# A mixture-of-experts tail without a combine stage: gated rows added into the output by the scatter

## The edit

The combine stage and its DRAM table go. During the attention stage SyncE stores each graph's residual into the output, which gets 256 more rows for the rows of no token. The gates travel in two more columns of the scattered rows, and the token number is written there as an integer, so that the expert stage only copies it. ScalarE multiplies each result row by its gate as it leaves PSUM, and GpSimd's scatter adds the row to the output in DRAM. A table says for each block how far the stores of the block before it must have come: all of it where the block starts an expert or is a trash block, one round earlier (which asks almost nothing) elsewhere.

```diff
-FIRST, TOKEN = HID, HID + 1
-WIDE = HID + 2
+FIRST, TOKEN, GATE = HID, HID + 1, HID + 2
+WIDE = HID + 4
...
+        L(dve.tensor_tensor(fresh[:, 1:NB], m.number[0:1, 1:NB], m.number[0:1, 0:NB - 1], ALU.not_equal))
+        L(dve.tensor_scalar(trash[:, :], m.number[0:1, :], float(E), None, ALU.is_ge))
+        L(dve.tensor_tensor(fresh[:, 1:NB], fresh[:, 1:NB], trash[:, 1:NB], ALU.max))
+        L(dve.scalar_tensor_tensor(fresh[:, 1:NB], fresh[:, 1:NB], float(16 * SUB),
+                                   m.blocks[0:1, NB + 1:2 * NB], ALU.mult, ALU.add))
+        L(dve.tensor_copy(fresh[:, 0:1], m.blocks[0:1, NB:NB + 1]))
+        dve.tensor_scalar(m.wait_i[:, :], fresh[:, :], float(16 * SUB), None, ALU.max).then_inc(self.tab_ready, 1)
...
+        sp.dma_start(self.out_d[TOKENS:TOKENS + BLOCK, :].rearrange("(p s) c -> p s c", s=SUB),
+                     self.empty[:, :, 0:HID]).then_inc(self.ends, 16)
...
+                    if tail:
+
+                        wait_alone(sp, m, x1_ready, b)
+                        sp.dma_start(out_d[bass.ds((b - 1) * NODES, NODES), :].rearrange(
+                                         "(t p) c -> p t c", p=P),
+                                     m.x[:, bass.ds((b - 1) * TILES, TILES), :]).then_inc(x1_stored, 16)
...
                     wait_alone(pool, m, y_ready, j + 1 + 1)
-                    wait_alone(pool, m, dest_ready, j + 1)
                     for t in range(SUB):
                         pool.indirect_dma_start(
-                            outs_d[:, :], bass.IndirectOffsetOnAxis(ap=dest[:, q, t:t + 1], axis=0),
-                            yr[:, q, t, :], None).then_inc(y_out[q], 16)
-                every_block(step)(pool)
+                            out_d[:, :], bass.IndirectOffsetOnAxis(
+                                ap=dest[:, q, t:t + 1], axis=0),
+                            yr[:, q, t, :], None, compute_op=ALU.add).then_inc(y_out[q], 16)
...
+                    if isinstance(r, int):
+                        if j > 0:
+                            pool.wait_ge(y_out[q - 1], 16 * SUB)
+                    else:
+                        before = pool.value_load(m.wait_i[0:1, bass.ds(j, 1)], min_val=16 * SUB,
+                                                 max_val=16 * SUB * (NB // DEEP))
+                        wait_alone(pool, m, y_out[(q - 1) % DEEP], before)
...
-                    dve.tensor_scalar(second[:, q, :], xr[:, q, :, FIRST], m.number[:, bass.ds(j, 1)],
-                                      float(TOKENS), ALU.not_equal, ALU.mult).then_inc(off_ready, 1)
-                    dve.wait_ge(off_ready, j + 1)
-                    if q % 2:
...
+                    dve.tensor_copy(dest[:, q, :], xr[:, q, :, TOKEN].bitcast(U32))
+                    dve.scalar_tensor_tensor(as_first[:, q % 2, :], xr[:, q, :, FIRST],
+                                             m.number[:, bass.ds(j, 1)], xr[:, q, :, GATE],
+                                             ALU.is_equal, ALU.mult)
+                    dve.scalar_tensor_tensor(as_second[:, q % 2, :], xr[:, q, :, FIRST],
+                                             m.number[:, bass.ds(j, 1)], xr[:, q, :, GATE + 1],
+                                             ALU.not_equal, ALU.mult).then_inc(picked, 1)
+                    dve.wait_ge(picked, j + 1)
+                    dve.tensor_tensor(gate[:, q, :], as_first[:, q % 2, :], as_second[:, q % 2, :],
+                                      ALU.add).then_inc(gate_ready, 1)
...
-                        act.copy(yr[:, (q - 1) % DEEP, :, :],
-                                 Y[:, 0:SUB * HID].rearrange("p (s c) -> p s c", s=SUB)
-                                 ).then_inc(y_ready, 1)
+                        act.wait_ge(gate_ready, j)
+                        for t in range(SUB):
+                            last = act.activation(yr[:, (q - 1) % DEEP, t, :], Y[:, t * P:(t + 1) * P],
+                                                  ACT.Copy, scale=gate[:, (q - 1) % DEEP, t:t + 1])
+                        last.then_inc(y_ready, 1)
...
-def stage_combine(nc, m, outs_d, out_d):
```

More of the change, by code:

```diff
@@ L55 @@
 EARLY = 2
-FIRST, TOKEN = HID, HID + 1
-WIDE = HID + 2
+FIRST, TOKEN, GATE = HID, HID + 1, HID + 2
+WIDE = HID + 4
+U32 = mybir.dt.uint32
 CONSTANTS = 9
@@ L135, in place @@
     m.small = sb("small_constants", [P, 2 * EXPERTS + TILES])
-    m.blocks = sb("block_numbers", [P, N_BLOCKS])
-    m.gates = sb("gates", [P, GRAPHS * TILES, TOP])
+    m.blocks = sb("block_numbers", [P, 2 * N_BLOCKS])
     m.seen = sb("seen_before", [P, 2, EXPERTS])
@@ L145, in place @@
     m.src_i = sb("read_row", [1, N_BLOCKS], mybir.dt.uint32)
+    m.wait_i = sb("stored_before", [1, N_BLOCKS], mybir.dt.uint32)
     m.w13_loaded = [sem(f"w13_loaded{q}") for q in range(DEEP)]
@@ L426, with __init__ @@
 class Tables:
-    def __init__(self, nc, ctx, m, rows_d, w13_d, w2_d, ex):
+    def __init__(self, nc, ctx, m, rows_d, w13_d, w2_d, out_d, ex):
         def sb(name, shape, dt=F32):
@@ L434, in __init__ @@
         E, NB, I32 = EXPERTS, N_BLOCKS, mybir.dt.int32
-        self.m, self.rows_d, self.w13_d, self.w2_d = m, rows_d, w13_d, w2_d
+        self.m, self.rows_d, self.w13_d, self.w2_d, self.out_d = m, rows_d, w13_d, w2_d, out_d
         self.empty = sb("empty_rows", [P, SUB, WIDE])
@@ L447, in __init__ @@
         self.src_f = sb("read_row_f", [1, NB])
+        self.fresh, self.trash = sb("starts_expert", [1, NB]), sb("is_past_all", [1, NB])
         self.end_i = sb("end_row", [1, E], mybir.dt.uint32)
@@ L458, in empty_rows @@
         pool.memset(empty[:, :, FIRST:TOKEN], -1.0)
-        pool.tensor_scalar(empty[:, :, TOKEN], m.small[:, 2 * EXPERTS:2 * EXPERTS + SUB],
+        pool.memset(empty[:, :, GATE:WIDE], 0.0)
+        pool.tensor_scalar(empty[:, :, TOKEN].bitcast(U32), m.small[:, 2 * EXPERTS:2 * EXPERTS + SUB],
                            float(TOKENS), 1.0, ALU.add, ALU.mult).then_inc(self.e_ready, 1)
@@ L483, in vector @@
         L(dve.tensor_tensor(first_b[:, :], last_b[:, :], many[:, :], ALU.subtract))
-        nb = m.blocks[0:1, :].unsqueeze(2).to_broadcast([1, NB, E])
+        nb = m.blocks[0:1, 0:NB].unsqueeze(2).to_broadcast([1, NB, E])
         def per_expert(a):
             return a.unsqueeze(1).to_broadcast([1, NB, E])
-        L(dve.tensor_tensor(past[:, :, :], m.blocks[:, :].unsqueeze(2).to_broadcast([P, NB, E]),
+        L(dve.tensor_tensor(past[:, :, :], m.blocks[:, 0:NB].unsqueeze(2).to_broadcast([P, NB, E]),
                             last_b[:, :].unsqueeze(1).to_broadcast([P, NB, E]), ALU.is_ge))
@@ L492, in vector @@
         L(dve.tensor_scalar(spill[:, :], m.number[0:1, :], float(E), float(TRASH), ALU.is_ge, ALU.mult))
+        fresh, trash = self.fresh, self.trash
+        L(dve.tensor_tensor(fresh[:, 1:NB], m.number[0:1, 1:NB], m.number[0:1, 0:NB - 1], ALU.not_equal))
[5 more added lines that the diff above has]
+        dve.tensor_scalar(m.wait_i[:, :], fresh[:, :], float(16 * SUB), None, ALU.max).then_inc(self.tab_ready, 1)
         L(dve.tensor_scalar(m.number[:, :], m.number[:, :], float(E - 1), None, ALU.min))
@@ L515, in sync, with stage_attention @@
         to_empty(TRASH)
-        sp.wait_ge(self.tab_ready, 1)
+        sp.dma_start(self.out_d[TOKENS:TOKENS + BLOCK, :].rearrange("(p s) c -> p s c", s=SUB),
+                     self.empty[:, :, 0:HID]).then_inc(self.ends, 16)
+        sp.wait_ge(self.tab_ready, 2)
         for q in range(EARLY):
             w13_in(sp, self.m, self.w13_d, expert(sp, self.m, q), q)
-        sp.wait_ge(self.ends, 16 * (EXPERTS + 1))
-        sp.wait_ge(self.tab_ready, 2)
-def stage_attention(nc, m, adj_d, qk_d, rows_d, w13_d, w2_d):
+        sp.wait_ge(self.ends, 16 * (EXPERTS + 2))
+        sp.wait_ge(self.tab_ready, 3)
+def stage_attention(nc, m, adj_d, qk_d, rows_d, w13_d, w2_d, out_d):
     with ExitStack() as ctx:
@@ L592, in stage_attention @@
         at_psum, at_ready = sem("attended_turned"), sem("attended_T_ready")
-        wo_psum, x1_ready = sem("output_ready"), sem("x1_ready")
+        wo_psum, x1_ready, x1_stored = sem("output_ready"), sem("x1_ready"), sem("x1_stored")
         ST = [m.psum[:, 0, :], m.psum[:, 1, :]]
@@ L624, in every_window @@
             return walk
-        tables = Tables(nc, ctx, m, rows_d, w13_d, w2_d, ex)
+        tables = Tables(nc, ctx, m, rows_d, w13_d, w2_d, out_d, ex)
         with nc.Block() as block:
@@ L668, in body @@
                         load_shift(b + 1, v, 0)
+                    if tail:
[3 more added lines that the diff above has]
+                                     m.x[:, bass.ds((b - 1) * TILES, TILES), :]).then_inc(x1_stored, 16)
                 every_window(body)(sp)
                 tables.sync(sp)
+                sp.wait_ge(x1_stored, 16 * GRAPHS)
             @block.gpsimd
@@ L803, in _ @@
                 for u in (0, 1):
-                    dve.tensor_scalar_add(xn[:, u, :, TOKEN], m.small[:, 2 * EXPERTS:],
```

(68 more changed lines are left out.)

## What the kernel has to compute

```python
x = x + gnn(layernorm(x), adj)            # softmax(q k / 4 + log(adj + 1e-6)) v, 8 heads
flat = layernorm(x).reshape(-1, 128)
probs = softmax(flat @ router_w.T)
topk_probs, topk_idx = top_k(probs, 2)
topk_probs = topk_probs / (topk_probs.sum(-1) + 1e-9)
gates = einsum("nk,nke->ne", topk_probs, one_hot(topk_idx, 8))
h = silu(flat @ w1[e].T) * (flat @ w3[e].T)   # for each expert e, 341 wide
y[:, e] = h @ w2[e].T
out = x + einsum("ne,nec->nc", gates, y)
```

## Baseline

| quantity | value |
|---|---|
| median of 3 runs | 1183.84 us (1182.27 to 1185.36) |
| the profiled execution, its time | 1186.04 us |
| its span in the profile | 1183.8 us |
| TensorE busy | 984.7 us (83%) |
| VectorE busy | 847.9 us (72%) |
| ScalarE busy | 576.8 us (49%) |
| GpSimd busy | 713.3 us (60%) |
| software DMA queue (the indirect transfers) | 8704 packets, 17.97 MB |
| read from and written to DRAM | 107.02 MB and 35.93 MB |

### Its profile

One profiled execution on the slowest core, in us unless ns is written; L12 is line 12 of the kernel. 1 busy time (PEld: TensorE's weight loads), 2 busy tenths in 40 slices (PEclk: granted clock), 3 DMA queues, 4 the chain that ended last, 5 costly groups with the idle time before them and its releaser, 6 DMA issues. The chain is left out here.

```text
span 1183.8 us, 22101 instructions
## 1 busy us (share of the span) xinstructions
PE 984.7 (83%) x5858; PEld 601.9 (51%) x5858; DVE 847.9 (72%) x1915; ACT 576.8 (49%) x1101; POOL 713.3 (60%) x526
## 2 busy tenths in 40 slices
PE   4664899999999899998999989872699999999900
PEld 2332233444444444444444344331699999999900
DVE  7995866776866776687677667334589898999734
ACT  5333266665665665566566556630233333333324
POOL 4775065576776676677667667666155555555534
PEclk9997599999999998999999899975699999999955
DMA  4557312332232132223213221002577777777468
GB/s 130 167 158 213 94 49 69 90 82 76 60 104 72 52 91 77 67 76 100 74 46 98 76 66 49 17 19 83 174 216 222 218 217 219 215 224 218 147 183 251
DMA packets 111558, 143.73 MB, mean 121 GB/s; under 512 B 18208, under 2 KB 83616, under 8 KB 111520
## 3 DMA queue, kind: packets, MB, share of 16 engines
q1 hardware_dynamic: 102816, 125.31, 37.6%
q0 software_dynamic: 8704, 17.97, 4.3%
HBM read 107.02 MB, written 35.93 MB: 121 GB/s over the span
## 5 line engine op out<-in xcount | busy, mean ns | idle before, releaser
L684 POOL TENSOR_TENSOR weights<-weights,adj_T 128x1024 f32<-128x1024 f32 x128 | 299.8, 2362 | 204.7 <-ACT weights L767 204.7
L767 ACT ACTIVATE weights<-psum 128x512 f32<-128x512 f32 x512 | 291.5, 596 | 193.0 <-PE psum L1016 180.2
L937 DVE TENSOR_REDUCE minus_max<-psum 128x2 f32<-128x1024 f32 x256 | 305.9, 1214 | 74.2 <-PE psum L1029 74.0
L1185 POOL DMA_INDIRECT outs_by_choice<-block_out,row_of_result x144 | 157.8, 1096 | 143.1 <-DVE row_of_result L1235 53.5
L1016 PE MATMUL psum<-q_stack,k_stack 98*128 98x512 bf16 x512 | 187.4, 401 | 37.0 <-ACT weights L767 35.8
L1014 PE MATMUL psum<-log_adj_T,four_ident 128*128 128x512 f32 x512 | 194.9, 493 | 0.9 <-ACT weights L767 0.6
L1029 PE MATMUL psum<-k_stack,q_stack 96*128 96x512 bf16 x512 | 165.4, 407 | 23.1 <-ACT four_ident L756 13.6
L1290 PE MATMUL psum<-block_T_parts,w_parts 128*128 128x256 f32 x1296 | 177.6, 292 | 2.5 <-DVE block_T_parts L1212 2.5
L1290 PEld LDWEIGHTS psum<-block_T_parts,w_parts 128*128 128x128 f32 x1296 | 162.4, 194 | 11.6 <-DVE block_T_parts L1212 6.2
L693 POOL DMA_INDIRECT rows_by_expert<-xn,row_index x128 | 127.4, 995 | 35.0 <-issue 32.1
L981 PE MATMUL psum<-weights,v_pad 128*32 128x512 f32 x1024 | 137.4, 609 | 0.4 <-POOL weights L684 0.4
(11 more groups left out here) (140 smaller groups left out, 1184.5 us busy)
## 6 DMA issues: line engine op xcount, KB each, us to landing
w_block<-w SPq DMA_DIRECT2D x72, 384.0 KB, 3.4
adj_T<-adjT SPq DMA_DIRECT2D x16, 1024.0 KB, 5.7
w_block<-w SPq DMA_DIRECT2D x72, 192.0 KB, 2.6
qk_parts_dram<-qk_parts SPq DMA_DIRECT2D x16, 768.0 KB, 4.1
q_stack<-qk_parts_dram SPq DMA_DIRECT2D x192, 64.0 KB, 2.2
k_stack<-qk_parts_dram SPq DMA_DIRECT2D x192, 64.0 KB, 2.2
block_rows<-rows_by_expert SPq DMA_DIRECT2D x72, 130.0 KB
results_of_choices<-outs_by_choice SPq DMA_DIRECT2D x32, 256.0 KB, 4.2
```

The lines of the kernel that those rows point to most:

```text
L684: pool.tensor_tensor(ex[:, s % RING, :, :], ex[:, s % RING, :, :], adj[:, u, s % HALF // 2, :].unsqueeze(1).to_broadcast([P, 2, NODES]), A ...
L767: act.activation(ex[:, s % RING, h, :], ST[h], ACT.Exp, scale=DH ** -0.5).then_inc(exp_ready, 1)
L937: dve.tensor_reduce(mx[:, 2 * (1 - u) + g, col:col + 2], SM[s % 2], AX.X, ALU.max, negate=True).then_inc(max_done, 1)
L1185: pool.indirect_dma_start(outs_d[:, :], bass.IndirectOffsetOnAxis(ap=dest[:, q, t:t + 1], axis=0), yr[:, q, t, :], None).then_inc(y_out[q] ...
```

## A guess before measuring

The expert stage, its blocks starting every 3.89 us with TensorE always busy, was to set the end: 1133 us without the combine, plus 1 for small added operations and 8 for trash blocks, gives 1142 us, range 1130 to 1165.

## Timing with the edit

Run time went up by 1.1%.

The changed kernel took 1197.74 us (median of 4 runs, 1192.98 to 1200.85) beside 1184.6 us for the kernel before. The ratio is 1.0109, with a 95% interval of 1.007 to 1.0148: it is slower by about 1%. The combine stage is gone, as forecast, and yet TensorE starts the last block's first matmuls 46 us later than before: at 1164.58 us of the span (timeline of TensorE in the changed kernel), against 1118.34.

The account below looks back on a forecast made before the run.

Parts of the forecast that it names:

- The combine stage's 51 us come back: End of the program: without the combine stage it ends after the last scatters, 51.0 us earlier, at about 1133.
- The filling of the output and the added VectorE operations: Attention stage hides nearly all residual stores and token copies; a small transfer and six VectorE operations before experts add 1 us.
- GpSimd's two issues of 1101 ns and a register load are below 3.89 us a block: Expert stage: GpSimd's two issues of 1101 ns and a register load per block stay below the 3.89 us block pace.
- The waits of the first blocks and of each new expert are absorbed by four buffers: Expert stage: new waits at the first blocks and every new expert are absorbed by four buffers, adding nothing.
- The trash blocks at the end: End of the expert stage: about four trash blocks, each some 2 us over the pace, give 8 us.
- The rival that was named: Expert stage: adding scatter raises block pace from 3.89 to above 4.6 us, 58 us more, about 1200; chance of slower 0.07.

## Afterwards

### Why the prediction was wrong

The forecast was 1142 us, faster, and the kernel took 1197.74 us, slower than the 1184.6 us of the kernel before. The main cause: with adding issues GpSimd needs 3.88 us a block in the expert stage, as long as TensorE's 3.89, so the waits that the change puts between blocks, and the register load that serves them, are added to the end nearly in full: GpSimd's idle time ahead of blocks, beyond its usual 0.30 us, sums to 66 us. With the scatter written plainly and every wait kept, the kernel took 1136.14 us; with the adding kept and the new waits gone (four tables in place of one output), 1137.85 us. Either half alone, the adding or the waits, costs little; together they cost 60 us. The kernel with the plain scatter is the one that the forecast priced, and it came within 6 us of it.

- **The combine stage's 51 us come back: right.** Both of those kernels have no combine stage, and they ended 45 and 44 us below the 1181.39 us of the kernel before in the same runs. The filling of the output and the added VectorE operations stayed hidden, as forecast: with the plain scatter the last issue started at 1127.46 us of the span, against 1127.06 in the kernel before.
- **GpSimd's two issues of 1101 ns and a register load are below 3.89 us a block: the size was wrong, and this is the step that failed first.** The plain issue was taken for the adding one. The adding issue measured 1.64 us in the expert stage; with the gap of 0.30 us ahead of each, which stood in no term, that is 3.88 us a block, TensorE's pace to within a hundredth. In the forecast GpSimd had over a microsecond to spare per block; in fact it had none.
- **The waits of the first blocks and of each new expert are absorbed by four buffers: wrong, and it follows from the step before.** Buffers hold a delay only if the late engine can catch up. With plain issues GpSimd caught up: it waited 3.97 us at an expert's first block, at 881 us of the span, and TensorE was busy in all of the time from 845 to 1080 us. With adding issues the gaps of 12.0 us (first blocks, which the change makes wait for one another though they belong to one expert) and 23.2 us (seven new experts) stayed in the sum.
- **The trash blocks at the end (the last four, which hold no token) cost 8 us: right in size.** The idle time before the four was 9.2 us.
- **Nothing was set down for ordinary blocks: a term was missing.** They wait for no new landing, but the register for the new wait was loaded behind the older wait for the block two before, with 1.6 us from that landing to the issue. With the load moved ahead of that wait the kernel took 1178.67 us, 19.1 us less, and idle time there fell from 21.8 to 3.2 us.
- **The rival that was named** (GpSimd or the DMA engines slow the block pace above 4.6 us, about 1200 us) gave the right time, in part by luck. Its mechanism was half of it: from the first issue to the last block's were 4.81 us a block (845.23 to 1186.60, 71 blocks), but longer issues alone do not make that pace. In the kernel with four tables they ran at 3.98 us a block (844.71 to 1127.17), and with the DMA engines busy 0.95 of the time TensorE was still busy in 119.69 of 120 us.

That the waits themselves are needed is in the Trainium skill, "DMA: Bandwidth & Descriptors", section "Rules for kernel authors": an accumulating DMA reads its destination and writes it later, and a write of the same bytes in between is lost, so the next one has to wait for the earlier one's semaphore. No run here shows such a loss. In the changed kernel's trace the price is 3 to 5 us of GpSimd's idle time at each place where an expert begins.

What stays open: of the remaining 40.8 us between the kernel with the load moved (1178.67) and the one without new waits (1137.85), the split into first blocks, experts and trash blocks is read from idle times in a trace, and no run took away one kind alone. The new waits were never taken away with the adding kept in one output of this kernel: one run did it with four tables, and one added into the results table of the kernel before (1194.28 us, a single run, beside 1181.39).

### What to carry to other kernels

When an operation changes its kind (plain to adding), price it anew for the engine that issues it, and compare that engine's work per step with the pace of the loop: a wait is free only as long as the engine that waits can catch up afterwards. Two changes that are each cheap can be dear together, so undo them one at a time before blaming either. Put register loads ahead of the waits in an engine's program, so that less stands between a landing and what it releases; here that was worth 19 us.

### What was not expected of the hardware

An adding scatter of 128 rows kept GpSimd for 1.55 us at least where a plain one took 0.95, and the software queue shows why it may: these lines are from part 3 of the page, of the kernel with the plain scatter and of the changed kernel (packets, MB, share of 16 engines).

```profile
q0 software_dynamic: 8704, 18.11, 4.5%
```

```profile
q0 software_dynamic: 24832, 18.11, 10.5%
```

The bytes are the same. With 272 plain scatters of 128 rows in the first, a plain one makes 8704 / 272 = 32 packets; 128 of the second kernel's are plain too, which leaves (24832 - 128 x 32) / 144 = 144 packets for an adding one, four and a half times as many. That more packets make the longer issue is argued from these numbers, not shown. And DMA engines that were busy 0.95 of the time (adding, without the new waits) in place of 0.73 (plain scatter), in the same stretch of 120 us, did not slow the walk over the blocks there: TensorE was busy 119.69 us and 120.00.
